# The bias terms of an attention layer, moved from TensorE's matmuls to ScalarE's copies and GpSimd

### What does this kernel compute?

```python
x = x + attn(layernorm(x))            # first attention, weights Wq Wk Wv Wo, biases bq bk bv bo
x = x + xattn(ctx_1024, layernorm(x)) # second attention, with symbol features in q, k and v
x = x + ffn(layernorm(x))             # routed experts

def attn(x):
    Q, K, V = (split_heads(x @ W.T + b) for W, b in ((Wq, bq), (Wk, bk), (Wv, bv)))
    scores = Q @ K.T / sqrt(8) + decay          # causal
    return merge_heads(softmax(scores) @ V) @ Wo.T + bo
```

### What was edited?

In the first attention the bias matmuls of query, key and value are left out. The query and key biases are per-partition columns that ScalarE adds when it copies the projections out of `front_ps` (the query's scaled first). The value bias is multiplied with the output weights once at the start and added to the output bias. In both attentions the output bias matmul is left out too: GpSimd adds `b_out` to a block of `x_all` after its layer norm was taken and before VectorE adds the attention's result. At the start there are three more transfers and a few small operations. In GpSimd's loop the final-deviation work moves ahead of the second subtraction of its pair.

```diff
+            sp.dma_start(b_col[:, :], a["b_col"]).then_inc(s_bcol, 16)
+            for att in range(2):
+                sp.dma_start(b_out[:, att, :],
+                             a["biases"][4 * att + 3:4 * att + 4, :].to_broadcast([P, D])).then_inc(s_bin, 16)
             load_x(1)
...
-                pe.matmul(out, bt[:, 4 * att + i, :], rows[:, :], start=True, stop=False)
+                if att:
+                    pe.matmul(out, bt[:, 4 * att + i, :], rows[:, :], start=True, stop=False)
                 pe.matmul(out, w_in[:, att, i, :], src[:, :, :].rearrange("d t c -> d (t c)"),
-                          start=False, stop=True).then_inc(signal, 1)
+                          start=(att == 0), stop=True).then_inc(signal, 1)
...
-                pe.matmul(front_ps[:, :, :], rows[:, 0:P], bt[:, 4 * att + 2, :].unsqueeze(1).to_broadcast([6, BLOCK, D]),
-                          start=True, stop=False, skip_group_check=True)
+                if att:
+                    pe.matmul(into[:, :, :], rows[:, 0:P], bt[:, 4 * att + 2, :].unsqueeze(1).to_broadcast([6, BLOCK, D]),
+                              start=True, stop=False, skip_group_check=True)
...
+            def fold_value_bias():
+                pe.wait_ge(s_vcol, 1)
+                pe.matmul(out_ps[:, 2 * P:2 * P + D], v_col[:, :], w_o[:, 0, :], start=True, stop=True).then_inc(s_vo, 1)
...
             def project_out(n, att):
                 pe.wait_ge(s_oTe, n + 1)
-                pe.matmul(y_ps, rows[:, 0:P], bt[:, 4 * att + 3, :].unsqueeze(1).to_broadcast([6, 2, D]),
-                          start=True, stop=False, skip_group_check=True)
                 for t in range(2):
-                    mm = pe.matmul(y_ps[:, t, :], oT[:, t, :], w_o[:, att, :], start=False, stop=(t == 1),
-                                   skip_group_check=True)
+                    mm = pe.matmul(y_ps[:, t, :], oT[:, t, :], w_o[:, att, :], start=True, stop=True)
                 mm.then_inc(s_y, 1)
...
+                    act.activation(k_sb[:, :], src, ACT.Identity, bias=b_col[:, 1:2]).then_inc(s_ke, 1)
...
+                    act.activation(q_sb[par][:, :, :], src[:, :, :], ACT.Identity, bias=q_bias[:, 0:1],
+                                   scale=HD ** -0.5).then_inc(s_qe, 1)
...
             def residual(n, b, att):
+                dve.wait_ge(s_bo, b + 1)
                 dve.wait_ge(s_y, n + 1)
...
+            def add_out_bias(b, att):
+                pool.wait_ge(s_ln, b + 1)
+                at = tiles(b * BLOCK, BLOCK, att)
+                pool.tensor_tensor(x_all[:, at, :], x_all[:, at, :],
+                                   b_out[:, att, :].unsqueeze(1).to_broadcast([P, BLOCK, D]), ALU.add).then_inc(s_bo, 1)
...
                     subtract_max(n, h, 0)
                     if h == 0 and near:
                         mask_bias(b + 1, 1 - par)
-                    subtract_max(n, h, 1)
                     if h == 1 and att == 1 and not (static and b < BLOCKS + 2):
                         final_deviation(b - BLOCKS - 2)
+                    subtract_max(n, h, 1)
+                    if h == 1 and near is not None:
+                        add_out_bias(b + 1, near)
```

More of the change, by code:

```diff
@@ L143, in attention @@
         w_sym = sb("w_sym", [SYM, 3, D])
+        b_out = sb("b_out", [P, 2, D])
+        b_col = sb("b_col", [P, 3])
+        q_bias = sb("q_bias", [P, 1])
+        v_col = sb("v_col", [P, P])
         sym_in = sb("sym_in", [SYM, 1])
@@ L246, in attention @@
         s_y = sem("s_y")
+        s_bcol = sem("s_bcol")
+        s_bin = sem("s_bin")
+        s_qb = sem("s_qb")
+        s_vcol = sem("s_vcol")
+        s_vo = sem("s_vo")
+        s_fold = sem("s_fold")
+        s_bo = sem("s_bo")
         s_res = sem("s_res")
@@ L375, in transpose_ctx, with project @@
                 mm.then_inc(s_cT, 1)
-            def project(t, src, signal):
-                out = front_ps[:, :, :].rearrange("p t c -> p (t c)")
+            def project(t, src, signal, into=front_ps):
+                out = into[:, :, :].rearrange("p t c -> p (t c)")
                 att, i = t // 2, t % 2
-                pe.matmul(out, bt[:, 4 * att + i, :], rows[:, :], start=True, stop=False)
+                if att:
+                    pe.matmul(out, bt[:, 4 * att + i, :], rows[:, :], start=True, stop=False)
                 pe.matmul(out, w_in[:, att, i, :], src[:, :, :].rearrange("d t c -> d (t c)"),
-                          start=False, stop=True).then_inc(signal, 1)
+                          start=(att == 0), stop=True).then_inc(signal, 1)
             def project_q(b, att):
@@ L392, in project_k, with project_v @@
                 project(2 * att + 1, cT if att else xT, s_k)
-            def project_v(b, att):
+            def project_v(b, att, into=front_ps):
                 src = cT if att else xT
                 pe.wait_ge(s_ke, b + 1)
-                pe.matmul(front_ps[:, :, :], rows[:, 0:P], bt[:, 4 * att + 2, :].unsqueeze(1).to_broadcast([6, BLOCK, D]),
-                          start=True, stop=False, skip_group_check=True)
+                if att:
+                    pe.matmul(into[:, :, :], rows[:, 0:P], bt[:, 4 * att + 2, :].unsqueeze(1).to_broadcast([6, BLOCK, D]),
+                              start=True, stop=False, skip_group_check=True)
                 for t in range(BLOCK):
-                    mm = pe.matmul(front_ps[:, t, :], src[:, t, :], w_v[:, att, :],
-                                   start=False, stop=(t == BLOCK - 1), skip_group_check=True)
+                    mm = pe.matmul(into[:, t, :], src[:, t, :], w_v[:, att, :],
+                                   start=(att == 0), stop=(att == 0 or t == BLOCK - 1), skip_group_check=True)
                 mm.then_inc(s_v, 1)
+            def fold_value_bias():
+                pe.wait_ge(s_vcol, 1)
+                pe.matmul(out_ps[:, 2 * P:2 * P + D], v_col[:, :], w_o[:, 0, :], start=True, stop=True).then_inc(s_vo, 1)
             def scores(n, h, b, par):
@@ L430, in values @@
                     after(pe, s_res, n)
+                    if isinstance(n, int) and n == 0:
+                        pe.wait_ge(s_tab, 1)
+                        pe.wait_ge(s_fold, 1)
                 for m in range(8):
@@ L455, in _ @@
             pe.wait_ge(s_w[0], 16)
+            fold_value_bias()
             pe.wait_ge(s_bt, 16 * 6)
@@ L522, in evacuate_ctx, with evacuate_k, evacuate_q, evacuate_v @@
                 act.activation(cT[:, :, :], front_ps[:, :, :], ACT.Copy).then_inc(s_cTe, 1)
-            def evacuate_k(b):
+            def evacuate_k(b, att):
                 act.wait_ge(s_k, b + 1)
                 after(act, s_kbd, b)
-                act.activation(k_sb[:, :], front_ps[:, :, :].rearrange("p t c -> p (t c)"), ACT.Copy).then_inc(s_ke, 1)
-            def evacuate_q(b, par):
-                act.wait_ge(s_q, b + 1)
-                act.activation(q_sb[par][:, :, :], front_ps[:, :, :], ACT.Copy, scale=HD ** -0.5).then_inc(s_qe, 1)
-            def evacuate_v(b, par):
+                src = front_ps[:, :, :].rearrange("p t c -> p (t c)")
+                if att:
+                    act.activation(k_sb[:, :], src, ACT.Copy).then_inc(s_ke, 1)
+                else:
+                    act.activation(k_sb[:, :], src, ACT.Identity, bias=b_col[:, 1:2]).then_inc(s_ke, 1)
+            def evacuate_q(b, par, att, src=front_ps):
+                act.wait_ge(s_q, b + 1)
+                if att:
+                    act.activation(q_sb[par][:, :, :], src[:, :, :], ACT.Copy, scale=HD ** -0.5).then_inc(s_qe, 1)
+                else:
+                    act.activation(q_sb[par][:, :, :], src[:, :, :], ACT.Identity, bias=q_bias[:, 0:1],
+                                   scale=HD ** -0.5).then_inc(s_qe, 1)
+            def evacuate_v(b, par, front=front_ps):
                 act.wait_ge(s_v, b + 1)
@@ L536, in evacuate_v @@
                     for h in range(2):
-                        src = front_ps[64 * s:64 * s + 64].rearrange("p t (m h e) -> p t m h e", m=8, h=2)[:, :, :, h, :]
+                        src = front[64 * s:64 * s + 64].rearrange("p t (m h e) -> p t m h e", m=8, h=2)[:, :, :, h, :]
                         dst = v_bd[par][64 * h:64 * h + 64].rearrange("p (t s) m h e -> p t s m h e", s=2)
@@ L554, in evacuate_out @@
                 act.activation(oT[:, :, :], oT_ps, ACT.Copy).then_inc(s_oTe, 1)
+            act.wait_ge(s_bcol, 16)
+            act.activation(q_bias[:, :], b_col[:, 0:1], ACT.Copy, scale=HD ** -0.5).then_inc(s_qb, 1)
+            act.wait_ge(s_qb, 1)
             evacuate_x(0)
-            evacuate_q(0, 0)
-            evacuate_k(0)
+            evacuate_q(0, 0, 0)
+            evacuate_k(0, 0)
             act.wait_ge(s_vz, 6)
@@ L570, in body @@
                     if h == 0 and near is not None:
-                        evacuate_q(b + 1, 1 - par)
+                        evacuate_q(b + 1, 1 - par, near)
                     if h == 1 and near is not None:
@@ L576, in body @@
```

(13 more changed lines are left out.)

### Where does the old version spend its time?

How to read it: one execution, slowest core, us unless ns; L and a number is a source line. 1 busy time by engine, 2 the same in 40 slices (tenths; PEclk the granted TensorE clock), 3 DMA queues, 4 the chain that set the end, 5 groups by cost and what they waited for, 6 DMA issues and landing times. The chain is left out here.

```text
span 945.4 us, 34477 instructions
## 1 busy us (share of the span) xinstructions
PE 666.9 (71%) x13229; PEld 473.0 (50%) x13229; DVE 643.0 (68%) x1758; ACT 498.8 (53%) x1015; POOL 541.1 (57%) x545
## 2 busy tenths in 40 slices
PE   2788888888888998899889889869401100059991
PEld 0455665566566666666666666644100000049881
DVE  4567777777777777888788877748698522337661
ACT  1456666666666766666666666536400134336550
POOL 1554665566566667767876876730000277727775
PEclk9989999999999999999999999959755555569996
DMA  3990000000000010000000030000000022235550
GB/s 89 304 288 5 2 0 0 0 0 0 0 0 1 16 26 17 16 24 14 12 12 24 14 95 7 4 2 0 1 0 0 34 101 106 106 97 164 156 155 22
DMA packets 50054, 45.27 MB, mean 48 GB/s; under 512 B 13033, under 2 KB 44979, under 8 KB 49996
## 3 DMA queue, kind: packets, MB, share of 16 engines
q1 hardware_dynamic: 44620, 31.81, 12.5%
q0 software_dynamic: 5376, 12.66, 3.8%
HBM read 22.28 MB, written 22.68 MB: 48 GB/s over the span
## 5 line engine op out<-in xcount | busy, mean ns | idle before, releaser
L791 POOL TENSOR_TENSOR logit<-logit,top 128x1024 f32<-128x1024 f32 x128 | 243.5, 1903 | 179.9 <-DVE top L678 179.3
L549 ACT ACTIVATE probT<-probT_ps 128x512 f32<-128x512 f32 x256 | 139.4, 595 | 97.0 <-PE probT_ps L423 96.2
L678 DVE TENSOR_REDUCE top<-logit 128x16 f32<-128x1024 f32 x128 | 155.6, 1216 | 2.2
L423 PE MATMUL probT_ps<-cst,logit 128*128 128x128 f32 x1024 | 142.8, 283 | 1.9 <-ACT logit L544 1.8
L544 ACT ACTIVATE logit<-logit 128x1024 f32<-128x1024 f32 x128 | 136.2, 1064 | 3.3 <-POOL logit L791 3.2
L986 POOL DMA_INDIRECT slots<-record,slot_of x64 | 61.7, 964 | 129.0 <-DVE record L1272 109.8
L423 PEld LDWEIGHTS probT_ps<-cst,logit 128*128 128x128 f32 x1024 | 112.1, 143 | 28.8 <-issue 19.2
L433 PEld LDWEIGHTS out_ps<-v_bd,probT 128*32 128x32 f32 x8192 | 83.3, 111 | 75.8 <-ACT probT L549 45.4
L433 PE MATMUL out_ps<-v_bd,probT 128*32 128x18 f32 x8192 | 96.0, 188 | 16.8 <-ACT probT L549 15.0
L762 POOL TENSOR_SCALAR k_bd<-k_sb,cst 128x512 f32<-128x512 f32 x128 | 86.2, 692 | 18.9 <-issue 15.6
L1382 PE MATMUL f_xT_ps<-cst,f_record 128*128 128x128 f32 x72 | 22.2, 308 | 101.5 <-DMA f_record<-slots 101.0
(11 more groups left out here) (181 smaller groups left out, 1199.1 us busy)
## 6 DMA issues: line engine op xcount, KB each, us to landing
slots<-empty SPq DMA_DIRECT2D x1, 9288.0 KB, 39.0
f_record<-slots SPq DMA_DIRECT2D x72, 129.0 KB
ctx_in<-in_ctx SPq DMA_DIRECT2D x16, 256.0 KB, 2.7
w<-in_L_ffn_W SPq DMA_DIRECT2D x16, 128.0 KB, 2.6
out<-res,token POOLq DMA_INDIRECT x72
slots<-record,slot_of POOLq DMA_INDIRECT x64, 2.5
cst<-in_cst SPq DMA_DIRECT2D x1, 924.0 KB, 17.2
x_all<-in_x SPq DMA_DIRECT2D x2, 256.0 KB, 3.1
```

Of the source, the lines that this page charges most:

```text
L423: mm = pe.transpose(probT_ps[:, m, :], logit[2 * w + t][:, 2 * m:2 * m + 2, :], ident)
L549: act.activation(probT[t][:, 4 * half:4 * half + 4, :], probT_ps[:, 4 * half:4 * half + 4, :], ACT.Copy).then_inc(s_pTe, 1)
L678: dve.tensor_reduce(top[2 * w + t][:, :], logit[2 * w + t][:, :, :], AX.X, ALU.max).then_inc(s_top, 1)
L791: pool.tensor_tensor(logit[2 * w + t][:, :, :], logit[2 * w + t][:, :, :], top[2 * w + t][:, :].unsqueeze(2).to_broadcast([P, HEADS, SEQ]) ...
```

### How fast was the old version?

| what | value |
|---|---|
| median of 3 runs | 942.92 us (941.99 to 945.97) |
| profiled execution, its own time | 947.48 us |
| its span in the trace | 945.4 us |
| TensorE, matmuls busy | 666.9 us, 71% |
| VectorE busy | 643.0 us, 68% |
| GpSimd busy | 541.1 us, 57% |
| ScalarE busy | 498.8 us, 53% |

### What happened to the run time?

The kernel now needs 3.3% less time.

The changed kernel takes 913.25 us (median of 4 runs, 912.82 to 914.58), the kernel before 942.45 us (median of 4, 941.70 to 945.97): a ratio of 0.9673, with a 95% interval from 0.9645 to 0.9701. It is 29.2 us faster; 22 were forecast. The profiled execution of the changed kernel took 912.82 us itself, with a span of 911.0 us; the one of before was among the longer ones of its kernel (947.48 us), so the two traces differ by 34.4 us, more than the medians.

A forecast was written before the change was run, and what follows sets the result against it. TensorE was taken to set the pace of both attention loops; removed bias matmuls were worth 21.6 + 6.7 = 28.3 us at most, about 22 kept: 942.9 - 22 = 921 us, 913 to 931 in 8 of 10 cases.

The forecast's parts named there:

- the price of a bias matmul: TensorE's stream: distance to the next matmul's start, 0.31 us for query, key and value each, 0.21 us per output bias.
- how much is kept: Whole kernel: about 22 of 28 us kept, since some gain turns into waits for ScalarE and VectorE.
- let them keep their size: ScalarE's copies, claimed to keep their size after the change.
- the forecast's full sum of 28.3: Both attentions, 16 blocks each: 21.6 + 6.7 = 28.3 us saved at most, before any deduction.
- priced at 0.42 us a block: Second attention: a block loses only two output biases, 0.42 us, or 6.7 us over 16 blocks.
- the delayed subtraction: GpSimd, second attention: moved final-deviation work delays one subtraction, which probably has slack; no size given.
- The strongest way to a slower end: Both attentions: GpSimd work delays subtractions and ScalarE's exponentials about 2 us in 32 blocks; 979 us; slower at all 0.05.
- The start cost little: Kernel start: more transfers may cost 1 to 2 us, which half-clock bias matmuls left out there give back.
- an estimate of 1.1: GpSimd's added 128x512 addition per block: 1.1 us, at no cost in the first attention, where GpSimd idled 4.87 us.

### Why the gain was larger than forecast

The kernel became faster because TensorE, which sets the pace of both loops, was relieved of bias matmuls; that was forecast, and it holds. With the query, key and value bias matmuls of the first attention put back alone, as idle work, and everything else of the change kept, the kernel took 935.09 us in place of 913.25, and a block of the first attention 18.03 us in place of 16.50. That is 1.53 of the 1.94 us by which a block became shorter; the rest, 0.41, fits the two output biases.

**The step that failed: the price of a bias matmul.** The forecast took the distance from the bias matmul's start to the start of the next matmul, 0.31 us, for the whole of what it costs, and came to 1.35 us per block (three of these and two output biases at 0.21). Measured were 0.51 us for each of the three, hence 3 x 0.51 + 2 x 0.21 = 1.95 us, against 1.94 seen (the 0.21 of an output bias is still the forecast's own). The distance misses what the small matmul does to its neighbours: around the query's, the group of matmuls ahead lasted 0.64 to 0.65 us with it and 0.55 without, the group behind 1.05 to 1.06 and 0.96.

A part of this comes from its 6 rows. Put back with 8 columns in place of 512, it still cost 0.30 us; with 8 columns in float32, 0.51; with 8 columns in bfloat16 and 128 rows, 0.11. With 128 rows the group ahead was back at 0.55 us, so its 0.10 belong to the rows. The group behind still took 1.03, so most of its 0.10 do not: they stay with any small matmul that was tried, and follow the lead that the next weight load gets. Without a small matmul the projection's weights began to load 0.11 us ahead of its matmul; behind one of 128 rows, which held the stream for 0.03 us, 0.03 us ahead; behind one of 6 rows, not ahead at all.

The Trainium skill, "TensorE: Matmul & The Clock Gate", section "Step-by-step: what each phase is for", says that weight loads are pulled ahead of running matmuls where their row groups do not conflict or where they go to the background weights. The trace agrees for the output projection and the query projection behind it, both of 128 rows (0.11 us ahead). It does not show it at every such place: the values matmuls behind the projection have 128 rows too, and their weights began to load with their matmuls (223.12 us for both, in the kernel before). That a matmul of 6 rows ended the lead on both its sides is what these runs showed; which condition inside the engine fails was not shown.

**The step that failed with it: how much is kept.** The forecast kept 22 of 28 us, since some gain would turn into waits for ScalarE and VectorE. In the first attention no such loss can be seen: 1.94 us of a price of 1.95 arrived. VectorE rose from 75.8 to 85.9 us of every 100, and ScalarE's copies of query and key grew from 0.60 to 0.69 us with the bias in them, where the forecast had let them keep their size; neither shows in the length of a block. That the whole gain, 29.2 us, lies so near the forecast's full sum of 28.3 is luck: the first attention gave more than its share and the second less.

**The second attention.** Here the price was right. An output bias begins out of TensorE's wait for ScalarE's copy, so that no group runs right ahead of it, and the output projection behind it takes 0.65 us with it and without it, since another bias matmul follows that stayed. Two output biases were priced at 0.42 us a block, and 0.43 came, with a total of 911.84 us, once GpSimd's addition was kept off VectorE's layer norm. As changed, only 0.27 came. The addition ran beside the layer norm, which took up to 1.76 us in place of 1.13; the residual behind it came later, and TensorE waited for it by up to 0.23 us in a block and 0.17 on average, which agrees with the 0.16 that the addition's later place brought back. The forecast had looked for GpSimd's cost in its length and in the delayed subtraction, where there was slack, and not in what it does to VectorE. The strongest way to a slower end, 2 us a block through late subtractions, did not occur: in the first attention GpSimd's wait ahead of a block's first subtraction, 4.87 us, fell to 2.89 but stayed, and blocks of both attentions became shorter.

The layer norm reads both `x_all` and the inverse deviation from SBUF, and the addition reads SBUF too. The Trainium skill, "SBUF — State Buffer", section "Who interferes with whom", says that a VectorE instruction with two SBUF inputs contends with a GpSimd instruction that reads SBUF, and calls the ports that they share "an exclusive lock". The trace agrees: a layer-norm step that began while an addition ran ended 0.15 us after it (0.146 to 0.153), in all 25 cases of the changed kernel. Two of them, from its timeline:

```profile
219.97 0.62 DVE L655 SCALAR_TENSOR_TENSOR xn<-x_all,mv,rstd 128x128 f32<-128x128 f32 x1
...
467.51 0.98 DVE L655 SCALAR_TENSOR_TENSOR xn<-x_all,mv,rstd 128x128 f32<-128x128 f32 x1
```

The additions beside them ran to 220.44 and 468.34 us, and these steps to 220.59 and 468.49. Of the other steps of the second attention's loop none took more than 0.347 us, and none did there when the addition was held back or left out. As the first line shows, the same happens in the first attention, where the layer norm took 1.41 us in place of 1.13; there the values matmuls did not wait for the residual, and no block became longer by it.

**The rest of the sum.** The start cost little, as forecast: the first layer norm began 1.72 us later (10.94 us in place of 9.22), behind the added transfers, and the first addition of the decay only 0.26 later (34.28 in place of 34.02): TensorE, whose projections of 512 columns took 2.08 us there against 1.12 in the loop, no longer had three bias matmuls of 0.51 to 0.54 us to run. GpSimd's addition took 1.27 us against an estimate of 1.1. Between the residuals of the first pair of tiles and the 28th the changed kernel gained 25.6 us in the traces, and 5.6 us from there to the 61st. The last three pairs add 2.9 us more, of which part may be the clock (below) and not the change; that may be some of why the two traces differ by 34.4 us and the medians by 29.2, but other executions of the kernel before have no trace, so this stays open.

### What carries over to other kernels?

Price a matmul for removal by what its neighbours also gain: look whether the weight load behind it begins ahead of its matmul. A matmul of 6 rows between matmuls of 128 rows cost 0.30 us here even with 8 columns, so a bias was cheaper in a copy that an engine makes anyway (ScalarE's two copies grew by 0.09 us each). When work is moved to GpSimd, look which VectorE instructions with two SBUF inputs will run beside it, and place it where VectorE is doing something else.

### What did the runs show of the hardware?

A float32 matmul with 6 rows and 8 columns held TensorE's stream as long as a bfloat16 one with 6 rows and 512 columns, 0.51 us each.

The granted clock fell from 1.00 to 0.50 (2.4 to 1.2 GHz) at the end of the second attention, but not at the same point. The windows of the kernel before, and then of the changed kernel, over the last pairs:

```profile
610.00:616.00 6.00, 4.46 (x117) 3.43 (x116) 4.39 (x6) 4.06 (x7) 3.81 (x2) 1.00 0.02 5
616.00:626.00 10.00, 7.70 (x155) 6.08 (x154) 6.19 (x15) 5.06 (x8) 6.56 (x8) 0.61 0.01 2
626.00:636.00 10.00, 6.25 (x143) 4.81 (x143) 1.92 (x8) 1.58 (x3) 0.10 (x1) 0.50 0.01 2
```

```profile
585.00:593.00 8.00, 4.51 (x150) 3.75 (x150) 6.05 (x15) 4.56 (x7) 6.17 (x8) 1.00 0.01 2
593.00:602.00 9.00, 4.41 (x142) 3.41 (x142) 2.15 (x8) 1.47 (x3) 0.44 (x2) 0.79 0.01 2
```

The fall came some two pairs of tiles ahead of the end of the attention in the kernel before, and with its last groups of matmuls in the changed kernel. The three pair distances at the end sum to 26.0 us before and to 23.2 after, and to between 21.8 and 23.0 in the other runs. In the windows ahead of the fall TensorE had been busy 4.46 of 6 us in the kernel before and 4.51 of 8 in the changed one. What set the moment of the fall was not tested.
